# A decoder layer on one core: routines for projections, row spreads and head steps, and the calls of four engines in another order

## The chip, the cores and the metric

The kernel runs on one core of one Trainium2 chip. The metric is the device time of the program in microseconds (us), the median of several executions. The engines are named as in the profile: PE is the matrix engine (PEld its weight loads), DVE the vector engine, ACT the scalar engine with its function tables, POOL the general engine, SP the engine that issues most DMAs. Each engine runs its own list of instructions in order; semaphores tie the lists together.

## What is computed

Two sequences of 256 tokens with 128 channels go through a decoder layer with normalisation after each part. The reference, cut to its core:

```python
# 1. self attention, 16 heads of 8 channels, causal
qkv = x @ w_qkv.T                          # q, k: rope, then rmsnorm over the head's 8 channels
attn = softmax(where(causal, q @ k.T * 8**-0.5, -inf))
x1 = layernorm(x + (attn @ v) @ w_out.T)
# 2. cross attention both ways with a context of 512 tokens, one head of 128 channels
char2sub = softmax(Qc @ Ks.T * s) @ Vs     # 256 x 512
sub2char = interp(softmax(Qs @ Kc.T * s) @ Vc)   # 512 x 256, then pairs averaged to 256
gate = sigmoid([char2sub, sub2char] @ Wg.T + bg)
x2 = layernorm(x1 + gate * char2sub + (1 - gate) * sub2char)
# 3. mixture of 8 experts, the top 2 by a router; every expert is computed
y = sum_e linear_e(gelu(gate_a_e(x2)) * gate_b_e(x2 * weight_e))
out = layernorm(x2 + y)
```

## The kernel before, in words

The work is written engine by engine as routines that each wait on semaphores and issue a few instructions; below the routines every engine has a list of calls written out by hand, and that list is the order of its work. `b` is the batch (0 or 1), `i` is q or k (0 or 1), `m` is one of the 32 heads of both batches, `n` one of 32 halves of an expert, `e` an expert.

- **Start.** PE runs 8 matmuls on a tile of zeros (`warm`), waits for the inputs, and projects q and k of each batch (`project(i, b)`). ACT squares the result (`square`, L391), PE averages the squares within each head (`mean_squares`), ACT makes the reciprocal root of it with a logarithm and an exponential (`rstd_of`, L397 and L398), DVE rotates and normalises (`rotate`, `normalise`). The result is cut into three bf16 pieces (`piece0`, L403, and `piece1`, L408, on ACT; `piece2` on DVE and POOL). For the first heads PE spreads the pieces into rows by a selection matmul (`rows(p)`), and ACT (L422, L423) and DVE copy them out (`rows_out(p)`); the next `rows` waits for both copies. The other heads get their rows through DMAs.
- **Heads.** For each head: `scores(m)` on PE, `maxes(m)` on DVE (mask and negated maximum, L692), `exps(m)` on ACT (L430, twice), `transposes(m)` on PE (L1140), `trans_out(m)` on DVE, or on ACT for every fourth head, and `values(m)` on PE, which also sums the exponentials. Four heads can be under way. After the 16 heads of a batch `sums(b)` on ACT takes the reciprocal of the sums, again as a logarithm and an exponential (L450 to L452), `attn_norm(b)` on DVE applies it, and `attn_out(b)` on PE projects.
- **Cross attention, gate.** `ctx_k`, `ctx_q`, `ctx_v`, `qk_char`, `v_char`, `s1`, `s2`, `pt1`, `pt2`, `c2s_mm`, `s2c_mm`, `gate_mm`, `mix_t` on PE, with their counterparts on ACT and DVE. Batch 0 is worked in between the heads of batch 1. `gate_of(b)` takes a hyperbolic tangent.
- **Experts.** `spread(m)`, `gate_a(n)`, `gate_b(n)`, `down(n)` on PE, `gelu(n)` and `x2c_hi_of` on ACT, `acts_of(n)`, `scaled`, `x2c_lo_of` on DVE. `split_weights(e)` on POOL cuts the weights in two parts.

ACT holds one set of functions at a time. The kernel before loads four sets in five places by hand: one that has logarithm and exponential at the very start (`natural_log_exp_and_others`), and later the set with hyperbolic tangent and exponential, and the set with gelu. Where an activation's function is not in the set that is loaded, the build puts a load ahead of it by itself; the kernel before has no such place.

Of the kernel before, what the change touches and what calls it, by code (L numbers as in the profile page):

```python
# [14 lines left out]
P = 128  # L15
# [28 lines left out]
def post_norm_decoder(nc, xT, x_tok, ctxT, w_qkv, w_out, w_x, small, gating, linear, const_f, const_b, out):  # L44
# [8 lines left out]
    with ctx:  # L53
# [248 lines left out]
        def _(pool):  # L302
# [53 lines left out]
            for m in range(0, 2):  # L356
                split_weights(m)
            rs_norm(0, 0)
            for m in range(2, 8):
                split_weights(m)  # L360
# [10 lines left out]
        def _(act):  # L371
# [67 lines left out]
            def heads(first, last):  # L439
                for m in range(first, last):  # L440
                    if m < 2 * NR - 2 and m % 2 == 0:
                        rows_out(m // 2 + 1)
                    if m >= 2 and (m - 2) % 4 == 3:
                        trans_out(m - 2)
                    exps(m)
# [77 lines left out]
            rstd_of(1, 1)  # L523
            rows_out(0)
            heads(0, 2)
            piece0(0, 1)
            piece0(1, 1)
            heads(2, 4)
            piece1(0, 1)
            piece1(1, 1)  # L530
            heads(4, H)
            exps(16)
            exps(17)
            trans_out(15)
            exps(18)
            exps(19)
            ctx_k_out(0)
            sums(0)
            exps(20)
            ctx_v_out(0)  # L540
            trans_out(19)
            for m in range(21, 25):
                exps(m)
            trans_out(23)
            for m in range(25, 28):
                exps(m)
            v_out(0)
            for m in range(28, 31):
                exps(m)
            exp1(0)  # L550
            exp2(0)
            trans_out(27)
            exps(31)
            exp1(1)
            exp2(1)
            ctx_k_out(1)
            pt1_out(0)
            trans_out(31)
            pt1_out(1)
            sums(1)  # L560
            c2s_out(0)
            ctx_v_out(1)
            table(tanh_set)
# [7 lines left out]
            exp2(3)  # L571
            pt1_out(3)
            route(0)
            c2s_out(1)
            x2c_hi_of(0)
            gate_of(1)
            x2c_hi_of(1)
            table(gelu_set)
            gelu(0)
            x2c_hi_of(2)  # L580
            gelu(1)
            gelu(2)
            x2c_hi_of(3)
            gelu(3)
            x2c_hi_of(4)
            gelu(4)
            gelu(5)
            x2c_hi_of(5)
            gelu(6)
            gelu(7)  # L590
            x2_hi_of(1)
            x2c_hi_of(6)
            for n in range(8, 11):
                gelu(n)
            table(tanh_set)
            route(1)
            x2c_hi_of(7)
            table(gelu_set)
            for n in range(11, 14):
                gelu(n)  # L600
            x2c_hi_of(8)
# [3 lines left out]
            gelu(16)  # L605
            x2c_hi_of(10)
            for n in range(17, 20):
                gelu(n)
            for n in range(20, B * E * HT):
                if n % HT == 0 and n // HT + 1 < B * E:  # L610
                    x2c_hi_of(n // HT + 1)
                gelu(n)
# [3 lines left out]
        def _(dve):  # L616
# [86 lines left out]
            def heads(first, last):  # L703
                for m in range(first, last):
                    if m < 2 * NR - 2 and m % 2 == 0:
                        rows_out(m // 2 + 1)
                    if m < M:
                        maxes(m)
                    if m >= 2 and (m - 2) % 4 != 3:
                        trans_out(m - 2)  # L710
# [174 lines left out]
            def ffn(first, last):  # L885
                for n in range(first, last):
                    acts_of(n)
                    if n % HT == 1 and n // HT + 2 < B * E:
                        scaled(n // HT + 2)
                    if n % HT == 0 and n // HT + 1 < B * E:  # L890
                        x2c_lo_of(n // HT + 1)
# [6 lines left out]
            normalise(0, 0)  # L898
            normalise(1, 0)
            rest1(0)  # L900
            rotate(0, 1)
            piece2(0)
            rotate(1, 1)
            rows_out(0)
            v_in(0)
            heads(0, 1)
            v_in(1)
            heads(1, 2)
            normalise(0, 1)
            normalise(1, 1)  # L910
            heads(2, 3)
            rest1(1)
            heads(3, 5)
            piece2(1)
            heads(5, H)
            maxes(16)
            maxes(17)
            trans_out(14)
            maxes(18)
            maxes(19)  # L920
# [3 lines left out]
            ctx_q_out(0)  # L924
            attn_norm(0)
            trans_out(18)
            maxes(21)
            norm1_in(0)
            maxes(22)
            maxes(23)  # L930
            trans_out(20)
            trans_out(21)
            maxes(24)
            trans_out(22)
            x1_out(0)
            for m in range(25, 28):
                maxes(m)
            xT_out(0, 0)
            trans_out(24)
            trans_out(25)  # L940
            maxes(28)
            trans_out(26)
            maxes(29)
            maxes(30)
            qk_out(0)
            max1(0)
            max2(0)
            p1_norm(0)
            maxes(31)
            max1(1)  # L950
            max2(1)
            trans_out(28)
            p1_norm(1)
            trans_out(29)
            pairs(0)
            trans_out(30)
            pt2_out(0)
            attn_norm(1)
# [614 lines left out]
```

## Time and profile before

| What | Before |
|---|---|
| Median of three runs | 156.73 us (156.59 to 157.85) |
| Span of the profiled execution, first to last instruction | 153.4 us |
| What lies around the span (median less span) | 3.3 us |
| PE busy | 136.2 us, 89% |
| DVE busy | 111.1 us, 72% |
| ACT busy | 80.1 us, 52% |
| Mean granted TensorE clock | 0.952 |

The profiled execution's own device time is not listed apart from its span, so sums are made on the span and carried over to the median with the 3.3 us around it. A busy share is an average over stages that differ; the tables of the next sections give them by stretch.

### The profile page before, as it was taken

How to read it: one execution, taken by the hardware profiler on the slowest of the kernel's cores; microseconds unless marked ns; L12 is line 12 of the kernel's file. 1: busy time of each engine (PE TensorE's matmuls, PEld its weight loads, DVE VectorE, ACT ScalarE, POOL GpSimd, SP SyncE). 2: the span in 40 equal slices, each digit the busy share in tenths (PEclk: the TensorE clock that was granted, in tenths of full speed). 3: DMA queues.
4: the chain of work that ended last, by engine and by line, in shares of the span. 5: the costliest groups of instructions: out<-in, count | busy, mean ns of one | idle time of the engine just before them, and what ended most of it. 6: DMA issues, size and time to landing. Idle time of an engine off the chain costs nothing.

```text
span 153.4 us, 2837 instructions
## 1 busy us (share of the span) xinstructions
PE 136.2 (89%) x870; PEld 111.9 (73%) x870; DVE 111.1 (72%) x393; ACT 80.1 (52%) x203; POOL 36.6 (24%) x60
## 2 busy tenths in 40 slices
PE   6983789999999989999998778887999999999950
PEld 2572456999988979769974357656899899898940
DVE  5898495598897999696277998678589747555551
ACT  3247487577898638496417373073438534343310
POOL 8973012000081499700020410006000000200002
PEclk9999955699999999999999999996999999999998
DMA  5940233249922013000000000000000000000000
GB/s 154 411 190 26 51 89 94 64 117 205 402 98 108 2 68 141 0 0 0 0 2 4 2 0 0 0 0 0 6 0 0 2 4 0 34 0 0 4 0 34
DMA packets 7350, 8.87 MB, mean 58 GB/s; under 512 B 872, under 2 KB 5288, under 8 KB 7208
## 3 DMA queue, kind: packets, MB, share of 16 engines
q1 hardware_dynamic: 6904, 7.83, 16.1%
q10 hardware_dynamic: 432, 0.87, 1.6%
q8 instruction: 7, 0.11, 0.3%
q14 instruction: 7, 0.06, 0.1%
HBM read 7.55 MB, written 1.15 MB: 57 GB/s over the span
## 4 chain that ended last, share of the span: by engine, by line
PE 74%; DVE 11%; issue 5%; ACT 4%; DMA 3%; POOLq 0%; DVEq 0%; POOL 0%; ACTq 0%
PE psum L1041 64%; PE psum L1140 7%; DMA sm_s<-small 3%; DVE arena L641 2%; DVE x L734 1%; DVE stats L724 1%; PE psum L1177 1%; PE psum L1220 1%; DVE pre L722 1%; DVE probsT L877 1%; DVE probs L692 1%; ACT VP L471 1%; ACT piece L403 1%; ACT probs L510 1%; ACT Q L423 1%
## 5 line engine op out<-in xcount | busy, mean ns | idle before, releaser
L430 ACT ACTIVATE probs<-probs,nmax 128x128 f32<-128x128 f32 x64 | 24.9, 446 | 7.9 <-DVE nmax L692 7.8
L1041 PE MATMUL psum<-probsT,VP 128*128 128x128 f32 (+1 forms) x128 | 27.1, 343 | 0.0
L1041 PEld LDWEIGHTS psum<-probsT,VP 128*128 128x128 f32 x128 | 22.7, 201 | 2.3 <-issue 0.4
L692 DVE CUSTOM_DVE_ANT_0 probs<-cf,psum 128x128 f32<-128x128 f32 x64 | 19.6, 349 | 3.9 <-PE psum L1041 3.4
L510 ACT ACTIVATE probs<-psum 128x256 f32<-128x256 f32 x32 | 12.0, 384 | 17.8 <-PE psum L1041 17.6
L338 POOL TENSOR_SCALAR sd<-mv 128x2 f32<-128x2 f32 x6 | 1.3, 220 | 82.6 <-DVE mv L727 82.6
L1041 PE MATMUL psum<-lin_s,probsT 128*128 128x128 f32 x128 | 19.8, 291 | 0.7 <-DVE probsT L877 0.7
L877 DVE TENSOR_TENSOR probsT<-psum,probs 128x256 f32<-128x256 f32 x32 | 12.7, 419 | 9.7 <-ACT probs L510 8.6
L1041 PEld LDWEIGHTS psum<-lin_s,probsT 128*128 128x128 f32 x128 | 16.9, 199 | 1.8 <-DVE probsT L877 1.0
L1140 PE MATMUL psum<-cf,probs 128*128 128x128 f32 x96 | 16.8, 292 | 0.0
L701 DVE COPY probsT<-psum 128x384 f32<-128x384 f32 x24 | 13.1, 552 | 0.3 <-PE psum L1140 0.2
L1140 PEld LDWEIGHTS psum<-cf,probs 128*128 128x128 f32 x96 | 11.6, 152 | 2.1 <-issue 1.6
L503 ACT ACTIVATE x2c_hi<-Q 128x256 fp32r<-128x256 f32 x16 | 6.6, 413 | 10.9 <-DVE Q L859 10.8
L1041 PE MATMUL psum<-x_hi,gat_hi 128*128 128x256 f32 x32 | 11.1, 347 | 1.0 <-DVE probsT L877 1.0
L1041 PE MATMUL psum<-K,Q 128*128 128x256 bf16 x64 | 10.3, 260 | 0.5 <-DVE nmax L692 0.5
L345 POOL TENSOR_TENSOR gat_lo<-piece,gat_hi 128x512 fp32r<-128x512 f32 x8 | 10.3, 1285 | 0.6
L1041 PE MATMUL psum<-x2c_hi,gat_hi 128*128 128x256 f32 x32 | 9.7, 304 | 0.0
L859 DVE TENSOR_TENSOR Q<-x2T,psum 128x256 f32<-128x256 f32 x16 | 6.6, 415 | 4.0 <-PE psum L1041 4.0
L1041 PE MATMUL psum<-x_lo,gat_hi 128*128 128x256 f32 x32 | 9.1, 285 | 0.0
L1041 PE MATMUL psum<-x_hi,gat_lo 128*128 128x256 f32 x32 | 9.1, 284 | 0.0
L1041 PE MATMUL psum<-x2c_hi,gat_lo 128*128 128x256 f32 x32 | 9.0, 280 | 0.0
L1041 PE MATMUL psum<-x2c_lo,gat_hi 128*128 128x256 f32 x32 | 9.0, 280 | 0.0
(159 smaller groups left out, 285.8 us busy)
## 6 DMA issues: line engine op xcount, KB each, us to landing
piece<-gating SPq DMA_DIRECT2D x8, 256.0 KB, 2.7
lin_s<-linear SPq DMA_DIRECT2D x1, 1024.0 KB, 6.5
cb<-const_b SPq DMA_DIRECT2D x1, 672.0 KB, 8.0
cf<-const_f SPq DMA_DIRECT2D x1, 544.0 KB, 4.8
ctxT_s<-ctxT SPq DMA_DIRECT2D x1, 512.0 KB, 6.8
wx_s<-w_x ACTq DMA_DIRECT2D x1, 512.0 KB, 7.4
k_rows<-piece SPq DMA_DIRECT2D x6, 64.0 KB, 2.1
K<-k_rows SPq DMA_DIRECT2D x2, 192.0 KB, 4.3
```

What stands on the lines that cost most here:

```text
L345: nc.gpsimd.tensor_tensor(gat_lo[:, e, :], raw[:, e % 3, :], gat_hi[:, e, :].bitcast(F32), ALU.subtract).then_inc(S["w_split"], 1)
L403: A(piece[:, i, 0, c], qkn[:, i, c], ACT.Copy).then_inc(S["p0"], 1)
L430: ins = A(p, p, ACT.Exp, scale=-1.0, bias=nmax[:, m, t:t + 1])
L503: A(x2c_hi[:, m % RING, :], x2c[:, m % RING, :], ACT.Copy).then_inc(S["x2c_hi_done"], 1)
L510: A(gl[:, n % 4, :], banks[FBANKS[n % 3]][:, 0:T], ACT.Gelu_apprx_tanh).then_inc(S["gl_done"], 1)
L641: V.tensor_tensor(rot_s[:, i, c], own[:, T:2 * T], constf("sin"), ALU.mult)
L692: ins = V.tensor_tensor_reduce(out=probs[:, m % 4, cols], in0=mask[:, P * (1 - t):], in1=score_bank(m)[:, cols], scale=1.0, scalar=FORBIDD ...
L701: V.tensor_copy(probsT[:, m % 4, :], trans_bank(m)[:, 0:BLOCKS * P]).then_inc(S["t_done_v"], 1)
L859: V.tensor_tensor(x2c[:, m % RING, :], x2T[:, b * T:(b + 1) * T], banks[SPREAD][:, 0:T], ALU.mult).then_inc(S["x2c_done"], 1)
L877: V.tensor_tensor(acts[:, n % 4, :], banks[FBANKS[n % 3]][:, T:2 * T], gl[:, n % 4, :], ALU.mult).then_inc(S["act_done"], 1)
L1041: return nc.tensor.matmul(out, lhsT, rhs, start=start, stop=stop, **kw)
L1140: ins = nc.tensor.transpose(trans_bank(m)[:, i * P:(i + 1) * P], probs[:, m % 4, i * P:(i + 1) * P], ident)
```

## The change

No operation of the computation is added or taken away, and no tile or bank is moved. The block helpers `heads` and `ffn` are gone and their loops are written out as calls; the projection of v, the six matmuls on `warm` in the middle of the start, and the waits for inputs became part of routines (`v_project`, `keep_warm`, the first `project`, the first `mean_squares`, the first `rows`). The calls on PE, ACT, DVE and POOL stand in another order nearly throughout. The explicit loads of ACT's function sets are other ones too. The core of the diff (the long lists are cut to the places spoken of here):

```diff
@@ POOL
-            for m in range(0, 2):
-                split_weights(m)
+            for n in range(0, 5):
+                split_weights(n)
             rs_norm(0, 0)
@@ ACT
+            table('exp_and_others')
+            table('gelu_apprx_tanh_and_others')
+            table('gelu_apprx_tanh_and_others')
             square(0, 0)
             square(1, 0)
+            table('exp_and_others')
             rstd_of(0, 0)
             rstd_of(1, 0)
             piece0(0, 0)
+            square(0, 1)
+            square(1, 1)
             piece0(1, 0)
-            square(0, 1)
+            rstd_of(0, 1)
             piece1(0, 0)
-            square(1, 1)
             piece1(1, 0)
-            rstd_of(0, 1)
             rstd_of(1, 1)
+            piece0(0, 1)
             rows_out(0)
...
             ctx_v_out(1)
-            table(tanh_set)
             gate_of(0)
...
             gate_of(1)
-            x2c_hi_of(1)
-            table(gelu_set)
-            gelu(0)
...
-            table(tanh_set)
             route(1)
-            x2c_hi_of(7)
-            table(gelu_set)
             for n in range(11, 14):
                 gelu(n)
@@ PE
-            project(0, 0)
-            project(1, 0)
-            pe.wait_ge(S["in_cf"], 16)
-            mean_squares(0, 0)
-            mean_squares(1, 0)
-            project(0, 1)
+            def keep_warm():
+                for _ in range(6):
+                    mm(banks[3][:, 0:480], warm[:, 0:P], warm[:, 0:480])
...
-            for _ in range(6):
-                mm(banks[3][:, 0:480], warm[:, 0:P], warm[:, 0:480])
-            pe.wait_ge(S["p2q"], 1)
-            pe.wait_ge(S["p2k"], 1)
+            keep_warm()
+            project(0, 0)
+            project(1, 0)
+            project(0, 1)
+            mean_squares(0, 0)
+            mean_squares(1, 0)
+            project(1, 1)
+            v_project()
+            mean_squares(0, 1)
+            mean_squares(1, 1)
             rows(0)
-            heads(0, H)
+            rows(1)
+            scores(0)
+            scores(1)
+            rows(2)
...
             pt1(1)
-            values(31)
             pt2(0)
+            attn_out(1)
             c2s_mm(0)
-            attn_out(1)
             s2c_mm(0)
...
-            ffn(20, B * E * HT)
-            down(B * E * HT - 1)
...
+            gate_a(31)
+            gate_b(31)
+            for n in range(27, 32):
+                down(n)
```

In the built program ACT has 5 table loads before and 19 after. The first place is ACT's start; L391 is `square`, L397 and L398 the logarithm and the exponential of `rstd_of`, `arena` holds their tiles. One piece of the difference:

```order
+L505 ACT_TABLE_LOAD
+L506 ACT_TABLE_LOAD
 L391 ACTIVATE arena<-psum 128x256 x2
+L510 ACT_TABLE_LOAD
+L397 ACT_TABLE_LOAD
 L397 ACTIVATE arena<-psum,eps_rms 128x256
+L398 ACT_TABLE_LOAD
 L398 ACTIVATE arena<-arena 128x256
+L397 ACT_TABLE_LOAD
 L397 ACTIVATE arena<-psum,eps_rms 128x256
+L398 ACT_TABLE_LOAD
 L398 ACTIVATE arena<-arena 128x256
```

Each logarithm and each exponential that follows one now has a load ahead of it; the second pair of `rstd_of` calls, a little later, has four more of the same kind.

The second place is PE's start, before the change:

```order
L1041 MATMUL psum<-warm 128x512 x8
L1041 MATMUL psum<-xT_s,wqkv_s 128x256 x4
L1041 MATMUL psum<-arena,cf 128x256 x2
L1041 MATMUL psum<-xT_s,wqkv_s 128x256 x4
L1041 MATMUL psum<-wqkv_s,xT_s 128x128 x4
L1041 MATMUL psum<-arena,cf 128x256 x2
L1041 MATMUL psum<-warm 128x480 x6
L1041 MATMUL psum<-piece,cb 128x256 x12
```

and after it (the helper's line is L1082 there):

```order
L1082 MATMUL psum<-warm 128x512 x8
L1082 MATMUL psum<-warm 128x480 x6
L1082 MATMUL psum<-xT_s,wqkv_s 128x256 x6
L1082 MATMUL psum<-arena,cf 128x256 x2
L1082 MATMUL psum<-xT_s,wqkv_s 128x256 x2
L1082 MATMUL psum<-wqkv_s,xT_s 128x128 x4
L1082 MATMUL psum<-arena,cf 128x256 x2
L1082 MATMUL psum<-piece,cb 128x256 x12
```

The six matmuls on `warm` moved from just ahead of the row spreads to ahead of the first projection, and a third projection stands ahead of the first averages.

The third place is ACT around `sums(0)` after the change (L443 and L444 are its logarithms, L445 its exponential, L416 is `ctx_v_out(0)`, L430 the exponentials of the heads):

```order
L416 ACTIVATE Vs<-psum 128x512
L430 ACTIVATE probs<-probs,nmax 128x128
L430 ACTIVATE probs<-probs,nmax 128x256
L443 ACT_TABLE_LOAD
L443 ACTIVATE x2T<-psum 64x256
L444 ACTIVATE x2T<-psum 64x256
L445 ACT_TABLE_LOAD
L445 ACTIVATE x2<-x2T 128x256
L430 ACTIVATE probs<-probs,nmax 128x128
L430 ACTIVATE probs<-probs,nmax 128x256
```

Two loads stand in `sums(0)` that were not there, and `sums(1)` has the same two.

## Rows read from the trace of the kernel before

**Rows 1.** The page: ACT's busy time, and busy tenths and clock in 40 slices.

```profile
PE 136.2 (89%) x870; PEld 111.9 (73%) x870; DVE 111.1 (72%) x393; ACT 80.1 (52%) x203; POOL 36.6 (24%) x60
...
ACT  3247487577898638496417373073438534343310
...
PEclk9999955699999999999999999996999999999998
```

**Rows 2.** ACT's groups by line: count, busy us, mean ns, idle before.

```profile
L397 ACT ACTIVATE arena<-psum,eps_rms 128x256 f32<-128x256 f32 x4 | 1.9, 466 | 0.9 <-PE psum L1041 0.9
L398 ACT ACTIVATE arena<-arena 128x256 f32<-128x256 f32 x4 | 1.7, 417 | 0.1
...
L403 ACT ACTIVATE piece<-arena 128x256 bf16<-128x256 f32 x4 | 1.5, 409 | 2.3 <-DVE arena L650 2.3
...
L422 ACT ACTIVATE Q<-psum 64x256 bf16<-64x256 f32 x4 | 1.5, 378 | 2.9 <-PE psum L1041 2.8
...
L382 ACT ACT_TABLE_LOAD x1 | 1.3, 1283 | 0.7 <-PEq L1566 0.7
```

**Rows 3.** ACT's instructions in order of time around one table load.

```profile
115.42 1.09 ACT L510 ACTIVATE probs<-psum 128x256 f32<-128x256 f32 x3 [1.76 <-PE psum L1041]
116.52 1.28 ACT L595 ACT_TABLE_LOAD   x1
117.82 0.49 ACT L493 ACTIVATE ex<-shift,rr 128x8 f32<-128x8 f32 x2
```

**Rows 4.** PE and ACT in order of time at the start.

```profile
1.17 3.60 PE L1041 MATMUL psum<-warm 128*128 128x512 bf16 x8 [1.17 <-DVE warm L626]
...
4.65 2.46 PE L1041 MATMUL psum<-xT_s,wqkv_s 128*128 128x256 f32 x8
...
7.15 0.39 ACT L391 ACTIVATE arena<-psum 128x256 f32<-128x256 f32 x1 [0.41 <-PE psum L1041]
...
15.07 1.38 PE L1041 MATMUL psum<-warm 128*128 128x480 bf16 x6
...
17.24 0.38 ACT L422 ACTIVATE Q<-psum 64x256 bf16<-64x256 f32 x1 [1.05 <-PE psum L1041]
...
19.75 1.46 PE L1041 MATMUL psum<-piece,cb 32*128 32x256 bf16 x6 [0.42 <-ACT Q L423]
...
26.30 0.38 ACT L422 ACTIVATE Q<-psum 64x256 bf16<-64x256 f32 x1 [0.86 <-PE psum L1041]
...
27.41 0.80 ACT L430 ACTIVATE probs<-probs,nmax 128x128 f32<-128x128 f32 x2 [0.34 <-DVE nmax L692]
```

**Rows 5.** Busy time by stretch: length, PE, PEld, DVE, ACT, POOL, clock, DMA.

```profile
20.00:28.00 8.00, 7.98 (x34) 5.49 (x33) 6.14 (x29) 6.45 (x18) 1.34 (x2) 0.50 0.36 97
28.00:80.00 52.00, 51.48 (x352) 45.09 (x351) 40.26 (x166) 33.62 (x88) 16.36 (x20) 0.99 0.29 87
80.00:108.00 28.00, 22.60 (x118) 16.63 (x117) 22.61 (x79) 12.61 (x31) 5.44 (x13) 0.94 0.00 1
104.00:108.00 4.00, 3.31 (x13) 2.89 (x14) 2.99 (x11) 0.77 (x3) 2.85 (x6) 0.58 0.00 0
108.00:148.00 40.00, 39.35 (x309) 35.98 (x309) 25.38 (x84) 18.41 (x46) 0.93 (x2) 1.00 0.02 5
```

**Rows 6.** The chain that ended last: one head on PE.

```profile
36.22 0.33 PE psum L1140 x3
36.55 0.82 PE psum L1041 x6
```

**Rows 7.** ACT and DVE in order of time around both `sums`.

```profile
46.71 0.38 ACT L450 ACTIVATE x2T<-psum 64x256 f32<-64x256 f32 x1 [0.20 <-PE psum L1041]
...
73.85 0.38 ACT L450 ACTIVATE x2T<-psum 64x256 f32<-64x256 f32 x1
...
76.20 0.41 DVE L715 TENSOR_TENSOR attnT<-psum,x 64x256 f32<-64x256 f32 x1
```

**Rows 8.** PE at its last matmul, with its wait.

```profile
147.58 0.71 PE L1041 MATMUL psum<-lin_s,probsT 128*128 128x128 f32 x4 [0.42 <-DVE probsT L877]
```

More of the change, by code:

```diff
@@ L605, in _ @@
             gelu(16)
+            gelu(17)
             x2c_hi_of(10)
-            for n in range(17, 20):
-                gelu(n)
-            for n in range(20, B * E * HT):
-                if n % HT == 0 and n // HT + 1 < B * E:
-                    x2c_hi_of(n // HT + 1)
+            gelu(18)
+            gelu(19)
+            x2c_hi_of(11)
+            gelu(20)
+            gelu(21)
+            x2c_hi_of(12)
+            for n in range(22, 25):
+                gelu(n)
+            x2c_hi_of(13)
+            gelu(25)
+            gelu(26)
+            x2c_hi_of(14)
+            gelu(27)
+            x2c_hi_of(15)
+            for n in range(28, 32):
                 gelu(n)
@@ L1152, in values @@
                    skip_group_check=True).then_inc(S["pv_done"], 1)
-            def heads(first, last):
-                for m in range(first, last):
-                    if m < 2 * NR - 2 and m % 2 == 0:
-                        rows(m // 2 + 1)
-                    if m < M:
-                        scores(m)
-                    if 2 <= m < M + 2:
-                        transposes(m - 2)
-                    if m >= 3:
-                        values(m - 3)
             def attn_out(b):
@@ L1319, in down @@
                 ins.then_inc(S["out_mm"], 1)
-            def ffn(first, last):
-                for n in range(first, last):
-                    gate_a(n)
-                    gate_b(n)
-                    if n % HT == 1 and n // HT + 2 < B * E:
-                        spread(n // HT + 2)
-                    if n >= 1:
-                        down(n - 1)
-            for _ in range(6):
-                mm(banks[3][:, 0:480], warm[:, 0:P], warm[:, 0:480])
-            pe.wait_ge(S["p2q"], 1)
@@ new lines, in _ @@
+            scores(3)
+            transposes(0)
+            rows(3)
+            scores(4)
+            transposes(1)
+            values(0)
+            transposes(2)
+            scores(5)
+            scores(6)
+            values(1)
+            transposes(3)
+            scores(7)
+            values(2)
+            transposes(4)
+            values(3)
+            transposes(5)
+            scores(8)
+            scores(9)
+            values(4)
+            transposes(6)
+            scores(10)
@@ new lines, in _ @@
+            values(5)
+            scores(11)
+            transposes(7)
+            values(6)
+            transposes(8)
+            values(7)
+            transposes(9)
+            values(8)
+            scores(12)
+            scores(13)
+            transposes(10)
+            values(9)
+            transposes(11)
+            scores(14)
+            scores(15)
+            values(10)
+            transposes(12)
+            values(11)
+            transposes(13)
+            ctx_k(0)
+            transposes(14)
@@ L1422, in _ @@
             c2s_mm(1)
+            comb_t(0)
             pt2(1)
-            comb_t(0)
+            gate_a(2)
+            spread(0)
+            gate_a(0)
+            gate_a(1)
             s2c_mm(1)
-            spread(0)
-            for n in range(0, 3):
-                gate_a(n)
-            gate_mm(1)
             spread(1)
@@ L1432, in _ @@
             gate_b(1)
+            gate_mm(1)
             spread(2)
-            mix_t(1)
+            down(0)
+            down(1)
             gate_b(2)
             spread(3)
+            gate_a(4)
             gate_a(3)
-            down(0)
-            down(1)
+            mix_t(1)
+            gate_b(3)
+            gate_a(5)
+            gate_b(4)
+            gate_b(5)
+            down(2)
             spread(4)
-            gate_a(4)
-            gate_a(5)
-            for n in range(3, 6):
-                gate_b(n)
+            down(3)
@@ new lines, in _ @@
+            down(17)
+            down(18)
+            gate_a(20)
+            gate_b(20)
+            down(19)
+            gate_b(21)
+            spread(12)
+            gate_a(22)
+            gate_b(22)
+            gate_a(23)
+            gate_b(23)
+            gate_a(24)
+            gate_b(24)
+            spread(13)
+            down(20)
+            gate_a(25)
+            gate_b(25)
+            gate_a(26)
+            down(21)
+            gate_b(26)
+            down(22)
+            down(23)
```

435 lines of the change are left out of this document (242 added, 193 removed).

## The prediction

> **What bounds the kernel now.** I read the stretches first, then the chain of waits, then ACT's groups. From 28 to 80 us PE is busy for 51.48 of 52 us and from 108 to 148 for 39.35 of 40 us [rows 5]: there only PE's own work counts, and an order of calls can give back no more than 0.52 and 0.65 us. The idle time of PE lies elsewhere: 5.40 us between 80 and 108 us (28.00 less 22.60), and the start. In the start PE waits for a chain in which ACT has a share. ACT is busy 52% of the span and only two to four tenths in the first three slices [rows 1], so it looks like an engine with room. That is the average that misleads here, because what the change puts on ACT stands in the few places where the others wait for it.
>
> **Table loads at the start.** The order of the built program shows 14 loads more. What it takes on a busy ACT is seen at L595: the activations before it end at 116.51 (115.42 + 1.09) and the next begins at 117.82 [rows 3], so a switch costs 1.31 us from end to begin. I take 1.3.
>
> The Trainium skill ("ScalarE: Activation LUTs", section "What ACT_TABLE_LOAD costs") adds a drain of about 1.38 us to each load, 2.66 us a switch. By rows 3 the trace does not agree: the gap is 1.31 us.
>
> The two loads ahead of `square` fall into ACT's idle time and cost nothing. From there on I walk ACT's list. PE first: the six matmuls of `keep_warm` now stand between the 8 warm ones and the first projection. They take 1.38 us at the clock they had at 15.07, and 3.60 / 8 x 480 / 512 x 6 = 2.5 us at the rate of the first eight [rows 4]. I take 2.0, so the projections begin near 6.65 instead of 4.65. Since the last part of a projection runs at the faster rate by then, the second square, which ended at 7.54 before (7.15 + 0.39, rows 4), ends near 8.7. From here ACT goes without a wait: the useless load of L510 and 8 loads in the four pairs (9 x 1.3 = 11.7), four logarithms and four exponentials (4 x 0.47 + 4 x 0.42 = 3.5), and two squares, three `piece0` and two `piece1` at 0.37 net of overlap (2.6) [rows 2, 4]. That makes 8.7 + 17.8 = 26.5 for the end of `piece0(0, 1)`, and `rows_out(0)` begins there. It began at 17.24 before [rows 4]: 9.3 us later. The averages, normalising and `piece2` of the other engines, the spread `rows(0)` (ready near 25) and the pieces' DMAs all lie beside this chain.
>
> Part of this comes back. The next three spreads are a loop of `rows` on PE and two copies on ACT. Before, `piece0`, `piece1` and four head exponentials stood in between; after, some of these are done or come later. Walking it with 1.3 us for a spread at the lower clock (1.46 us busy with its end at 19.75, rows 4), 0.78 for two copies (2 x 0.38 and the gap) and 0.8 for `exps`, I get `rows_out(3)` at 33.9 against 26.30, 7.6 later, and `exps(4)` 8 later than 27.41 [rows 4]. PE is worse off: between the third spread and that point it did 8 us of gapless work at half clock (7.98 of 8.00 us at 0.50, that is 1.2 GHz, rows 5), and the same work now starts near 29.75 instead of 19.75, 10 us later. When the clock rises is the open point. Before, it fell after pauses of PE near 18 us and came back after 28; now PE pauses for most of 10 to 27 us, and the matmuls that bridged a pause at 15.07 are gone from there. If it returns as late after the spreads resume as it did before, the shift is 10; if it returns within the 3.4 us that it needed in the dip of 104 to 108 us (clock 0.58 over 4 us, rows 5), PE catches up and ACT's 7 to 8 remains. **I take 9.0, with ends 7 and 10.** The stage behind is bound by PE, with nothing to absorb it.
>
> **Loads in the sums.** `sums(0)` has two logarithms, a load, an exponential, and a load ahead of them which itself waits for nothing, so it can run while ACT waits for the last `values` of the batch (ACT waited 0.20 us there before, at 46.71, rows 7). Behind it in ACT's queue stand `exps(20)` and the rest, on which `transposes(20)` waits. From the end of `values(15)`: 0.38 + 0.39 + 1.3 + 0.42 + 0.8 = 3.3 us to `exps(20)`. PE has meanwhile two transposes (0.33 each), three scores (0.17 each) and two `values` (0.65 each), by rows 6 where a head's 0.82 are `values` and scores: 2.5 us of cover. Difference 0.8, plus a little of the first load: **1.0, ends 0 and 2.6**, the latter if both loads count in full. `sums(1)`: its inner load makes `attn_norm(1)` ready at 76.4 if the logarithms start at 73.85 as before; before, `attn_norm(1)` began at 76.20 [rows 7], held back by `pt2_out(0)`, which now stands behind it. `attn_out(1)` is also moved ahead of `c2s_mm(0)`, whose work then fills the wait for the norm. **0.1, ends -0.3 and 1.3.** If the cover of `pt1` and `pt2` work is gone the full load shows.
>
> **The middle, 80 to 108 us.** The load ahead of `gate_of(0)` is gone, but the tanh waits for a `gate_mm(0)` that now comes after `x_t(0, 1)` and `ctx_v(1)`, so the load's 1.3 us were beside other work before and give nothing. `x1_out(1)` no longer stands behind `s2c_out` and `ctx_q_out` (0.4 earlier), and `qk_out(1)` stands behind a later `mix(0)` (0.7 later). The first gelu's load is automatic and may run in ACT's wait for `gates_mm`. **0, ends -1 and +1.** POOL now has five splits instead of two ahead of `rs_norm(0, 0)`, but `attn_out(0)`, from which the norm gets its input, stands behind three more `values` (some 2.6 us of PE's list), and the weights' DMAs shift with the start; I put this at nothing inside the same ends.
>
> **Experts and tail.** PE's work is the same. What an order can win is the pauses of the first gates and the dip of the clock at 104 to 108 [rows 5], about 2 us at best; the new order puts `down(0)` and `down(1)` early, where they wait for gelu and product of their own gates, which can lose about as much. **-0.5, ends -2 and +1.5.** At the end five `down` calls now stand behind the last gate; four of them (about 0.36 each) cover the gelu and the product (0.4 each), for which PE waited 0.42 before its last matmuls [rows 8]. **-0.4.**
>
> **Sum.** 9.0 + 1.0 + 0.1 + 0 - 0.5 - 0.4 = 9.2 us. The profiled span goes from 153.4 to 162.6, and with the 3.3 us around it the time is 165.9; on the median, 156.73 + 9.2 = 165.9 us. All low ends together give 7 + 0 - 0.3 - 1 - 2 - 0.4 = 3.3 (160.0), all high ends 10 + 2.6 + 1.3 + 1 + 1.5 - 0.4 = 16.0 (172.7).
>
> **Rivals.**
> - *The clock returns early and the order wins in the middle.* Half of PE's 5.40 idle us (2.7) and the dip (1.5) come back, and the start costs 7: about 156.7 + 7 + 0.6 - 4.2 - 0.4 = 159.7, so 158.5 to 162. For it: PE is idle there and the lists of PE and ACT were both rearranged. Against it: the chain there runs through DVE and ACT one after the other, DVE is busy for 22.61 of 28 us [rows 5]. Chance 0.14.
> - *ACT's delays cascade.* ACT needs 0.8 to 0.9 us of each head's 1.15 [rows 6]; after a late `sums(0)` it catches up slowly, and each fourth head waits for its copy too. With the high ends of sums, clock and experts: 169 to 173. Chance 0.13.
> - *A switch between dependent activations costs double*, since the logarithm must have written before its table is replaced: another 1.28 us on the 11 loads on the path (9 at the start, one in each `sums`), 14 us, 180. Against it, rows 3, though the activations there do not depend on each other. Chance 0.04. This is the result to which the drain on the skill's page "ScalarE: Activation LUTs" points.
> - *Faster.* The loads carry no wait for data, so if ACT's queue let them run ahead, all would fall into the idle time of the start, where ACT is busy two to four tenths [rows 1], and only the rearranged middle would show: 156.7 - 2.7 - 1.5 - 0.4 = about 152. It decides from the point where ACT has more idle time ahead of `rows_out(0)` than the 11.7 us of loads; before, it had about 9 us there (the first four slices of rows 1, 3.8 us each, 3, 2, 4 and 7 tenths busy), much of it in front of the squares. Chance 0.03.
> - *No change*: the start's shift is absorbed because the DMAs and not ACT set when heads 8 and up can run. The DMAs hang on the same pieces and shift too. Chance 0.03.
>
> **How the numbers follow.** The forecast, 162 to 169, has 0.63; with the rivals that makes 1. The range 160 to 171 leaves out the double switch, no change and faster (0.10) and the outer parts of two rivals (about 0.1). A measurement of this kernel can tell about 1% from no change. Faster by over 1%: 0.03; within 1%: 0.03; slower by over 1%: 0.94.
>
> **What the profile after would show.** ACT near gapless from 8.7 to 26.5 us with nine loads of 1.28, `rows_out(0)` near 26.5, low clock until some 37 us, then a gapless PE as before but some 9 us later; a wait of PE for `exps(20)` of about 1 us; idle time of 80 to 108 us moved to 90 to 117 but about as long; no wait before PE's last matmuls. The prediction is wrong if loads overlap with anything, if a switch costs clearly more than 1.3 us, or if the clock's low stretch is much shorter or longer than the 10 us of before.

## The result

The kernel after takes 164.0 us (median of 4, 163.09 to 164.42), the kernel before 156.66 us (median of 4, 155.3 to 157.85). The ratio is 1.048, with a 95% interval of 1.041 to 1.056: 7.3 us slower. The profiled span is 162.4 us, against 153.4 before. Here and below a median is of all executions of a kernel, and a ratio is of those within 1.5% of its fastest, against executions of the kernel before that ran beside it.

The two differences, 7.3 in the medians and 9.0 in the spans, need a word. Each run lists its span beside its time, and the rest is 1.7 to 1.9 us in all of them (164.23 less 162.4 here). So the profile of before is of an execution of 155.3 us, the shortest of the four, and not of the median; the 3.3 us that stands ahead as "around the span" mixed two executions. A second profile of the kernel before, below, is of 156.93 us with a span of 155.1.

The page of after: busy times, then the tenths of ACT and the clock in 40 slices.

```profile
PE 137.2 (84%) x870; PEld 112.8 (69%) x870; DVE 111.9 (69%) x393; ACT 97.9 (60%) x217; POOL 36.4 (22%) x60
...
ACT  7399997857785995469592136524544756353500
...
PEclk9998555569999999999996999996999999999999
```

PE, DVE and POOL do what they did. ACT has 17.8 us more (97.9 less 80.1, rows 1), and 14 loads of 1.283 make 18.0. It is full in the slices three to six, where it was at four to eight tenths before, and the low clock now begins in the fourth slice.

ACT in order of time at the start (start, length, line, operation; in brackets the idle time before and its end), against rows 3 and 4:

```profile
7.77 0.38 ACT L391 ACTIVATE arena<-psum 128x256 f32<-128x256 f32 x1 [0.48 <-PE psum L1082]
8.17 1.28 ACT L510 ACT_TABLE_LOAD   x1
9.46 1.28 ACT L397 ACT_TABLE_LOAD   x1
10.75 0.47 ACT L397 ACTIVATE arena<-psum,eps_rms 128x256 f32<-128x256 f32 x1
11.24 1.28 ACT L398 ACT_TABLE_LOAD   x1
12.54 0.42 ACT L398 ACTIVATE arena<-arena 128x256 f32<-128x256 f32 x1
12.97 1.28 ACT L397 ACT_TABLE_LOAD   x1
...
24.84 0.42 ACT L398 ACTIVATE arena<-arena 128x256 f32<-128x256 f32 x1
25.16 0.40 ACT L403 ACTIVATE piece<-arena 128x256 bf16<-128x256 f32 x1
25.47 0.36 ACT L422 ACTIVATE Q<-psum 64x256 bf16<-64x256 f32 x1
```

There is hardly any idle time in it (ACT is busy for 17.75 us of the 18 up to 26, below). A switch between two activations that depend on each other costs 1.32 us: the logarithm ends at 11.22 (10.75 + 0.47) and the exponential begins at 12.54. `rows_out(0)` (the first L422) begins at 25.47; in [rows 4] it was 17.24.

The same place in PE's list, and the two waits that the loads in the sums leave there:

```profile
17.09 1.22 PE L1082 MATMUL psum<-arena,cf 128*128 128x256 f32 x2 [5.88 <-ACT arena L391]
21.28 1.19 PE L1082 MATMUL psum<-arena,cf 128*128 128x256 f32 x2 [2.96 <-ACT arena L398]
...
26.28 1.46 PE L1082 MATMUL psum<-piece,cb 32*128 32x256 bf16 x6 [2.21 <-ACT Q L423]
...
60.05 0.55 PE L1182 MATMUL psum<-cf,probs 128*128 128x128 f32 x3 [1.42 <-ACT probs L430]
...
86.81 1.19 PE L1082 MATMUL psum<-wout_s,attnT 128*128 128x128 f32 x4 [1.43 <-DVE attnT L724]
```

PE waits 5.88 and 2.96 us for ACT in the start. At 60.05 it waits for `exps(20)` behind `sums(0)`, at 86.81 for `attn_norm(1)` behind `sums(1)`. The stretches of after, with the columns of rows 5:

```profile
8.00:26.00 18.00, 7.05 (x29) 4.46 (x27) 10.25 (x29) 17.75 (x27) 3.96 (x13) 0.69 0.15 51
15.00:35.00 20.00, 12.46 (x49) 7.16 (x50) 11.54 (x42) 17.47 (x36) 2.67 (x4) 0.50 0.22 58
...
87.00:91.00 4.00, 4.00 (x14) 3.45 (x15) 2.06 (x8) 0.17 (x1) 0.94 (x2) 0.62 0.01 2
...
108.00:114.00 6.00, 6.00 (x32) 4.69 (x32) 2.14 (x5) 1.70 (x2) 0.00 (x0) 0.72 0.00 0
...
118.00:156.00 38.00, 38.00 (x304) 34.93 (x303) 28.48 (x94) 19.22 (x47) 3.79 (x8) 1.00 0.02 5
```

The clock is at its lower level (1.2 GHz) from 15 to 35 us, 20 us against some 10 before (from 19 to 29 us there; rows 5 have 8 of them). But PE waits for much of the first part of it: of the 20 us it is busy for 12.46. The clock is low a second time around 88 us, from the end of the pause that PE leaves at 86.81, and a third time from 111 to 114; before had one such dip behind the start, at 104 to 108. From 118 to 156 us PE has no idle time at all; before it had 0.65 us in 40.

### The profile page after: what moved, and what is told of

It reads as the page before. It is cut to its first block, busy times and chain, and to the rows that moved or that the text cites. A ratio compares the mean times of both kernels' runs of the same rounds, so it can differ in the third digit from the quotient of the medians.

```text
span 162.4 us, 2850 instructions
## 1 busy us (share of the span) xinstructions
PE 137.2 (84%) x870; PEld 112.8 (69%) x870; DVE 111.9 (69%) x393; ACT 97.9 (60%) x217; POOL 36.4 (22%) x60
## 4 chain that ended last, share of the span: by engine, by line
PE 65%; ACT 18%; DVE 10%; issue 4%; POOLq 0%; DVEq 0%; POOL 0%
PE psum L1082 59%; PE psum L1182 6%; ACT L397 3%; ACT L398 2%; ACT L445 2%; ACT L443 2%; ACT probs L430 1%; DVE x L742 1%; ACT arena L397 1%; ACT arena L398 1%; DVE VP L770 1%; ACT L510 1%; DVE nm L758 1%; ACT arena L391 1%; ACT piece L403 1%
## 5 line engine op out<-in xcount | busy, mean ns | idle before, releaser
L430 ACT ACTIVATE probs<-probs,nmax 128x128 f32<-128x128 f32 x64 | 24.5, 445 | 7.3 <-DVE nmax L708 7.0
L1082 PE MATMUL psum<-probsT,VP 128*128 128x128 f32 (+1 forms) x128 | 26.1, 338 | 0.0
L1082 PEld LDWEIGHTS psum<-probsT,VP 128*128 128x128 f32 x128 | 21.8, 195 | 2.4 <-issue 0.5
L503 ACT ACTIVATE probs<-psum 128x256 f32<-128x256 f32 x32 | 11.9, 383 | 14.6 <-PE psum L1082 13.7
L1082 PE MATMUL psum<-lin_s,probsT 128*128 128x128 f32 x128 | 17.6, 280 | 0.0
L1182 PE MATMUL psum<-cf,probs 128*128 128x128 f32 x96 | 16.1, 286 | 1.4 <-ACT probs L430 1.4
L1082 PEld LDWEIGHTS psum<-lin_s,probsT 128*128 128x128 f32 x128 | 15.6, 191 | 0.7
L1182 PEld LDWEIGHTS psum<-cf,probs 128*128 128x128 f32 x96 | 11.9, 150 | 3.7 <-ACT probs L430 1.9
L1082 PE MATMUL psum<-x_hi,gat_hi 128*128 128x256 f32 x32 | 11.0, 344 | 0.0
L1082 PE MATMUL psum<-arena,cf 128*128 128x256 f32 x8 | 3.4, 542 | 8.8 <-ACT arena L391 5.9
L1082 PE MATMUL psum<-K,Q 128*128 128x256 bf16 x64 | 9.9, 264 | 0.0
L1082 PE MATMUL psum<-x2c_hi,gat_hi 128*128 128x256 f32 x32 | 9.5, 297 | 0.0
L344 POOL CAST gat_hi<-piece 128x512 fp32r<-128x512 f32 x8 | 4.9, 612 | 20.5 <-DMA piece<-gating 20.5
L1082 PE MATMUL psum<-x_lo,gat_hi 128*128 128x256 f32 x32 | 9.2, 288 | 0.0
L1082 PE MATMUL psum<-x_hi,gat_lo 128*128 128x256 f32 x32 | 9.2, 288 | 0.0
L1082 PE MATMUL psum<-x2c_lo,gat_hi 128*128 128x256 f32 x32 | 8.9, 279 | 0.0
```

What stands on the lines that cost most here:

```text
L344: link(nc.gpsimd.tensor_copy(gat_hi[:, e, :], raw[:, e % 3, :]))
L430: ins = A(p, p, ACT.Exp, scale=-1.0, bias=nmax[:, m, t:t + 1])
L503: A(gl[:, n % 4, :], banks[FBANKS[n % 3]][:, 0:T], ACT.Gelu_apprx_tanh).then_inc(S["gl_done"], 1)
L1082: return nc.tensor.matmul(out, lhsT, rhs, start=start, stop=stop, **kw)
L1182: ins = nc.tensor.transpose(trans_bank(m)[:, i * P:(i + 1) * P], probs[:, m % 4, i * P:(i + 1) * P], ident)
```

## The experiments

Ten more kernels were run, and the kernel before once more. The times in brackets behind a median are the lowest and the highest. "The one-set kernel" is the first of them.

The runs came in three groups, and the median of the kernel before was 156.77 us beside the first (one set, loads in before, loads in the sums, bridges in after), 155.76 beside the second (warm matmuls, old end of the experts, bridges in the one-set kernel, the kernel before again) and 155.81 beside the third (the rest). So a difference between kernels of different groups is uncertain by about 1 us.

### The loads without the order, and the order without the loads

**One set.** The order of after, and the set with logarithm and exponential left in place, 5 loads:

```diff
-            table('exp_and_others')
-            table('gelu_apprx_tanh_and_others')
-            table('gelu_apprx_tanh_and_others')
             square(0, 0)
             square(1, 0)
-            table('exp_and_others')
             rstd_of(0, 0)
```

> The kernel after, with its four loads by hand ahead of rstd_of taken out, so that the set with logarithm and exponential loaded first serves the start and both sums (5 loads instead of 19); the order of all calls stays. Theory A (the loads cost the time): the start's shift of 7.7 us and the 1.7 us at the sums go, 164.0 - 9.4 = 154.6, so 153.5 to 156.5; PE starts the second spread near 18 us. Theory B (the order of the start and the middle costs a good part, the loads are partly beside it): 158 to 161.

Measured: 154.31 us (153.37 to 154.76), ratio to before 0.984 (0.978 to 0.990). Theory A holds. With its loads put right the new order is 2.4 us faster than before, so the loads cost 9.7 us (164.0 less 154.3) and hid a gain. One load of this kernel stands where after has none: the set in use when `gate_of(0)` comes lacks the hyperbolic tangent (in after, `sums(1)` had just loaded one that has it), and DVE waits 1.84 us for its result (0.99 in after). So the 9.7 us are net of that.

```profile
81.98 1.28 ACT L476 ACT_TABLE_LOAD   x1
...
83.86 0.43 DVE L794 SCALAR_TENSOR_TENSOR VP<-res,arena 128x256 f32<-128x256 f32 x1 [1.84 <-ACT res L476]
```

**Loads in before.** The other corner, the order of before with the loads of after:

```diff
-            table(tanh_set)
...
-            table(gelu_set)
...
+            table('exp_and_others')
+            table('gelu_apprx_tanh_and_others')
+            table('gelu_apprx_tanh_and_others')
             square(0, 0)
             square(1, 0)
+            table('exp_and_others')
             rstd_of(0, 0)
```

> The kernel before in its own order, with the loads of the kernel after (19 loads). Theory A: the start shifts by 7 to 9 us and sums(0) and sums(1) by 1 to 2 together, so 156.7 + 8.5 to 10.5 = 165 to 167, more than the kernel after, whose order wins some 2 to 3 us in the experts. Theory B: the loads alone cost only 4 to 5 us, 160 to 162.

Measured: 168.21 us (168.03 to 169.8), ratio 1.076 (1.069 to 1.083). The loads cost 11.4 us in the old order, and the result is 1.2 above the upper end of what was expected. With the loads the new order is worth 4.2 us (168.21 less 164.0), without them 2.4. One stretch of this kernel:

```profile
14.00:40.00 26.00, 17.79 (x65) 10.40 (x66) 12.60 (x49) 19.55 (x40) 2.85 (x4) 0.50 0.17 45
```

The lower clock lasts at least 26 us here, against 20 in after. That the longer stretch is what makes the loads dearer in this order is likely, but no run shows it by itself.

**Loads in the sums alone.** The one-set kernel with one line that brings back the loads of both sums, 8 loads:

```diff
             exps(19)
+            table('natural_log')
             sums(0)
```

> As the one-set kernel, with the set natural_log loaded by hand ahead of sums(0), so that both sums have their two loads as in the kernel after, and the start has none (8 loads). Theory A: 1.5 to 2.5 us above the one-set kernel, with PE's wait of 1.4 us for exps(20) and its wait for attn_norm(1) both back. Theory B (these waits would be there without the loads, from the order): within 0.7 us of it.

Measured: 155.06 us (154.98 to 155.86), 0.75 above the one-set kernel. Both waits are back in the same size as in after:

```profile
PE psum L1079 <- DVE attnT L721: 1.4, 1, 1.4
PE psum L1179 <- ACT probs L430: 1.4, 1, 1.4
```

The expectation was off in size, not in the waits; one reason is that the load ahead of `gate_of(0)` is gone again in this kernel, and the bridged pair below has another. This kernel also isolates the start, since it differs from after in nothing but the eleven loads of the start. `rows_out(0)`, and the last norm's first operation on DVE:

```profile
17.13 0.38 ACT L422 ACTIVATE Q<-psum 64x256 bf16<-64x256 f32 x1 [0.35 <-PE psum L1079]
...
148.97 0.42 DVE L727 TENSOR_TENSOR pre<-psum,x 128x256 f32<-128x256 f32 x1 [1.29 <-PE psum L1079]
```

and the latter in after:

```profile
157.34 0.42 DVE L730 TENSOR_TENSOR pre<-psum,x 128x256 f32<-128x256 f32 x1 [1.29 <-PE psum L1082]
```

25.47 less 17.13 is 8.34 us, and 157.34 less 148.97 is 8.37 us. In this pair of profiles nothing behind the start gave any of it back or added to it. By medians the start is 8.9 us (164.0 less 155.06); the profile of the kernel with loads in the sums alone is of its longest execution.

### The order's own parts

**Warm matmuls where they were.** The one-set kernel with `keep_warm()` ahead of `rows(0)`:

```diff
-            keep_warm()
             project(0, 0)
...
+            keep_warm()
             rows(0)
             rows(1)
```

> The one-set kernel with the six keep_warm matmuls back where the kernel before had them, ahead of rows(0). Theory A (their place is nearly neutral: ahead of the projections they delay the squares by 1 us, but DVE and POOL set the pieces anyway): within 0.7 us of the one-set kernel, 153.6 to 155.0, with the clock falling later than at 15 us. Theory B (the move was a gain of the new order, part of its 2.4 us): 155.3 or more.

Measured: 153.13 us (150.87 to 153.97), ratio 0.973 (0.964 to 0.983). All its executions lie below the one-set median, by 0.3 to 3.4 us, but in another group, and the intervals of the ratios overlap (0.978 to 0.990 for the one-set kernel). Nothing suggests that the move of these six matmuls won anything. Theory B falls; the median also lies 0.5 below what Theory A allowed. The clock fell at 18 us, not at 15.

**The old order for the last 12 expert halves:**

```diff
-            gate_a(21)
             down(17)
             down(18)
...
+            for n in range(20, 32):
+                gate_a(n)
+                gate_b(n)
+                if n % HT == 1 and n // HT + 2 < B * E:
+                    spread(n // HT + 2)
+                down(n - 1)
+            down(31)
```

> The one-set kernel with the last 12 halves of experts (n from 20) in the order of the kernel before on PE, ACT and DVE. If the tail is what the new order wins there: 0.4 to 0.6 us above the one-set kernel, with PE waiting some 0.4 us ahead of its last matmuls again; if the whole gain of 2.4 us sat in the experts' new order: 2 us above it.

Measured: 154.66 us (154.25 to 155.75, 9 runs), 0.35 above the one-set kernel, with intervals that overlap (0.988 to 0.996 against 0.978 to 0.990). By the ratios it would be 1.3 us, since the kernels are of different groups. The wait at the end is back:

```profile
146.99 0.71 PE L1055 MATMUL psum<-lin_s,probsT 128*128 128x128 f32 x4 [0.45 <-DVE probsT L871]
```

That fits the 0.4 of the tail and speaks against the end of the experts as the place of the whole gain, without ruling it out.

### The clock

**Bridges in after.** 58 more matmuls on the zero tile in PE's pauses of the start:

```diff
             v_project()
+            keep_warm(28)
             mean_squares(0, 1)
+            keep_warm(15)
             mean_squares(1, 1)
+            keep_warm(5)
             rows(0)
+            pe.wait_ge(S['rot_done'], 3)
+            for _ in range(10):
+                mm(banks[2][:, 0:480], warm[:, 0:P], warm[:, 0:480])
             rows(1)
```

> The kernel after with 58 more matmuls on the zero tile in PE's pauses of the start (28, 15, 5 and 10), so that the clock does not fall before the spreads. If the low clock from 14 to 35 us makes 1 to 3 us of the start's shift (PE bound behind it): 161 to 163, clock 1.00 throughout the start. If ACT's loads alone set the start and PE catches up anyway: no change, 163.5 to 164.5.

Measured: 164.64 us (160.8 to 166.65), which settles nothing by itself: its executions lie 6 us apart. The profile is of one of the longer ones.

```profile
12.00:29.00 17.00, 15.48 (x83) 7.50 (x80) 8.62 (x30) 16.57 (x30) 2.15 (x4) 1.00 0.11 30
29.00:37.00 8.00, 8.00 (x42) 6.04 (x39) 5.68 (x28) 5.07 (x14) 0.53 (x1) 0.57 0.32 84
```

The full clock held to 29 us, and then fell for all that, with PE busy for 8.00 of 8 us behind it. In this profile the bridges won nothing: the logarithms of `sums(1)` begin at 83.23 us, against 83.28 in after. In after the first 13 us of the low stretch, up to the third spread at 28.59, hold pauses of PE for ACT, and the bridges raised the clock there only. The 1.7 us by which this profile is longer come later: its third low stretch lasts from 108 to 115 us, against 111 to 114 in after. The mean clock of the run with 160.8 us was 0.975, at 163.3 us 0.964, and at 165.98 and 166.65 us 0.943 and 0.944.

**Bridges in the one-set kernel**, 17 matmuls at the same places (4, 5, 4, 4):

> The one-set kernel with 17 more matmuls on the zero tile in PE's pauses of the start (4, 5, 4, 4). If the low clock from 15 to 29 us costs, as PE is bound behind it: 1 to 3 us less, 151.5 to 153.3, clock 1.00 until the spreads are through. If the clock falls during the spreads all the same, as it did at 29 us with the bridges in the kernel after: within 1 us of the one-set kernel.

Measured: 149.5 us (149.15 to 151.23), ratio 0.959 (0.953 to 0.964): 4.8 us below the one-set kernel by the medians, 4.0 by the ratios (the groups differ) and 3.3 by the profiles (149.4 against 152.7 us); more than expected by each. In these rows the clock column is the third from the right:

```profile
12.00:22.00 10.00, 8.98 (x57) 4.74 (x56) 9.29 (x38) 8.75 (x25) 2.69 (x4) 1.00 0.18 46
22.00:26.00 4.00, 4.00 (x21) 3.52 (x19) 2.81 (x13) 2.75 (x8) 0.00 (x0) 0.57 0.35 95
94.00:101.00 7.00, 7.00 (x27) 5.58 (x27) 1.88 (x4) 1.70 (x2) 0.00 (x0) 0.52 0.00 0
```

and the one-set kernel without bridges, in its two low stretches:

```profile
16.00:29.00 13.00, 12.03 (x53) 7.87 (x52) 8.80 (x38) 8.19 (x22) 1.34 (x2) 0.50 0.30 81
97.00:105.00 8.00, 8.00 (x36) 6.50 (x36) 2.87 (x6) 1.97 (x3) 0.00 (x0) 0.57 0.00 0
```

The first low stretch went from 13 us to under 4. The second, some 7 us long, is still there, and PE is full in it.

**Bridges in both places**: the same kernel with 19 more ahead of `mix_t(0)`, `s2(2)`, `x_t(1, 0)`, `c2s_mm(1)`, `comb_t(0)` and `pt2(1)` (6, 1, 2, 3, 5, 2), on bank 4, which is free there.

> The kernel with one set and a bridged start, with 19 more matmuls on the zero tile in PE's pauses of the middle (6, 1, 2, 3, 5, 2). If the second low stretch (93 to 101 us there, half clock) costs what the row times say, some 2 to 3 us: 146.5 to 148.5. If the clock falls in the middle whatever fills it, or the chain through DVE hides it: within 1 us of 149.5.

Measured: 148.13 us (146.99 to 150.11), ratio 0.947 (0.941 to 0.953). This is the fastest kernel of the study, 1.4 us below the one bridged in the start alone, though the executions of the two overlap. In the profile, which is of its longest execution, the clock is full throughout the middle (it was low from 57 to 61 us, among the heads):

```profile
80.00:110.00 30.00, 29.35 (x174) 21.47 (x173) 24.23 (x84) 15.50 (x39) 5.04 (x12) 1.00 0.00 1
```

**The loads of the sums again, in the bridged kernel**: this kernel with `table('natural_log')` ahead of `sums(0)`.

> The kernel bridged in both places, with natural_log loaded by hand ahead of sums(0), so that both sums have their loads. With the clock out of play, the waits for exps(20) and attn_norm(1) (1.4 us each in the kernel after) should cost what they show on the last norm: 1.5 to 3 us above the kernel bridged in both places. If the middle absorbs the second wait, 0.7 to 1.5 us.

Measured: 149.97 us (148.94 to 151.42), 1.8 above (ratio 0.959 with 0.952 to 0.965, against 0.947 with 0.941 to 0.953), and 1.5 above if only the executions of the ratios are taken. So the sums' loads cost 1.5 to 1.8 us here. The clock was not out of play, as was meant: it fell from 75 to 78 us, again from the end of PE's wait for `attn_norm(1)`, and `c2s_mm(0)` behind it ran at the lower level:

```profile
75.22 1.20 PE L1079 MATMUL psum<-wout_s,attnT 128*128 128x128 f32 x4 [1.43 <-DVE attnT L721]
76.21 2.96 PE L1079 MATMUL psum<-arena,Vs 128*128 128x256 f32 x8
```

And the figure is net of the load ahead of `gate_of(0)`, which only the kernel without loads in its sums has. Between the two unbridged kernels the difference was only 0.75. There the one without these loads had a longer second low stretch (about 7 us from 98, above); in the profiles it is 2.9 us ahead in the middle (the first `x2T` copy at 89.35 against 92.25) and 1.4 ahead at the end.

**Bridges in before**: 17 at the same places of its start (8, 5, and 4 behind the first spread).

> The kernel before with 17 more matmuls on the zero tile in PE's pauses of the start (8, 5, 4). Theory A (the new order and the clock are separate things): it gains 3 to 5 us like the new order with one set did, 152 to 153.5, and stays 2 to 3 us above the bridged new order of 149.5. Theory B (the new order's 2.4 us was only a better clock in the start): it comes within 1 us of 149.5.

Measured: 155.04 us (150.88 to 155.67). Three executions lie at 154.8 to 155.7 with a mean clock of 0.960 to 0.965, one at 150.88 with 0.987. In the profile the bridges held the clock, which fell behind them:

```profile
12.00:23.00 11.00, 9.69 (x57) 5.06 (x55) 8.36 (x34) 7.50 (x22) 1.85 (x3) 1.00 0.21 56
24.00:31.00 7.00, 7.00 (x33) 5.43 (x32) 3.30 (x15) 4.34 (x12) 0.67 (x1) 0.54 0.33 84
```

Neither theory is settled by it: three executions lie 5.3 to 6.2 us above the bridged new order, more than A allowed, and the fourth 1.4 above it, more than B allowed. What stays of the order's 2.4 us when the clock is the same in both is open.

**Before once more:**

> The kernel before once more, for a second profile of it: its first one has a span 1 to 2 us below the other executions. If the difference lies in the clock, the low stretches together are longer here by 2 to 4 us and every wait is the same.

Measured: 156.93 us, span 155.1, mean clock 0.942 (0.952 in the first profile).

```profile
14.00:18.00 4.00, 3.44 (x9) 1.47 (x10) 1.89 (x4) 1.31 (x3) 0.52 (x1) 0.57 0.19 50
21.00:32.00 11.00, 10.68 (x47) 7.85 (x48) 7.61 (x37) 7.82 (x22) 1.34 (x2) 0.53 0.30 80
```

It has a low stretch from 14 to 18 us that the first profile does not have, and `rows_out(0)` begins at 18.80, not 17.24. The clock makes that difference: PE's last averages and the six warm matmuls begin at the same time or half a microsecond later than in the first profile, and take 1.19 and 2.46 us here, against 0.67 and 1.38.

```profile
14.56 1.19 PE L1041 MATMUL psum<-arena,cf 128*128 128x256 f32 x2 [1.14 <-ACT arena L398]
15.54 2.46 PE L1041 MATMUL psum<-warm 128*128 128x480 bf16 x6
```

Behind it the distance stays: 1.69 us at `sums(0)` (46.71 against 48.40), 1.67 at the first `x2T` copy (88.69 against 90.36), 1.7 in the spans. So the very same kernel differs by 1.7 us between these two profiles with the moments at which the clock falls. All executions together lie 2.5 us apart.

## Why the prediction was right, and where it missed

**The mechanism and the place** were right: four pairs of logarithm and exponential, each with two loads, on an ACT that the others wait for. The one-set kernel gives 9.7 us back, and the kernel with loads in the sums alone shows that the start is 8.9 of them (predicted 9.0). The walk of ACT's list gave `rows_out(0)` at 26.5; it was at 25.47, since the second square ended at 8.15 instead of 8.7 (the 14 warm matmuls ahead of it took 4.83 us instead of 5.6) and the rest of ACT's list took 17.3 us instead of 17.8.

**The price of a switch** was right: 1.31 us predicted, 1.32 measured between dependent activations. The rival that it costs double there is gone with that row. The Trainium skill ("ScalarE: Activation LUTs", section "What ACT_TABLE_LOAD costs") gives 1283 ns for the load, which the trace has to the nanosecond, and 1380 ns for a drain behind it. The trace does not agree with the second: the whole switch took 1.32 us.

**PE's catch-up**: the step took 9.0 between 7 (clock returns early) and 10 (late). The third spread, put near 29.75, began at 28.59 (19.75 before). The clock returned near 35 us, some 7 us later, and against the kernel with loads in the sums alone the shift is 8.34 from `rows_out(0)` to the end. The median's 8.9 holds 0.6 that the pair of profiles does not show. One sign that the prediction named for its being wrong did come: a low stretch "much shorter or longer than the 10 us of before" (it was 20). It was the wrong sign to choose, since the first 13 us of that stretch lie where PE waits for ACT anyway, and only the last 7 slow work that PE does without a pause; its own "low clock until some 37 us" was near.

**The sums**: predicted 1.0 + 0.1, with the waits for `exps(20)` and `attn_norm(1)`. The first wait was 1.42 us. For the second, 0.1 was a miss: PE waited 1.43, because its cover, `pt1(1)` and `pt2(0)`, was 2.3 us (83.06 to 85.4) against 3.6 of ACT and DVE, and the old wait by `pt2_out(0)` was no measure of that. Together the two cost 1.5 to 1.8 us in the bridged kernel and 0.75 without bridges, in both less what the load ahead of `gate_of(0)` costs.

**The middle**: predicted 0, ends -1 and +1. In the profiles the shift grows from 10.1 at the norm's input behind `attn_out(1)` (77.98 to 88.11) to 11.9 at `qk_out(1)` (83.99 to 95.91), 1.8 more. The step that failed is "`c2s_mm(0)`'s work then fills the wait for the norm": the clock fell at the end of the 1.43 us pause, the eight matmuls of `c2s_mm(0)` took 2.99 us instead of 1.95, and `x_t(0, 1)` came late behind them. In the one-set kernel, with full clock, they took 1.89. The first line is of after, the second of the one-set kernel:

```profile
87.80 2.99 PE L1082 MATMUL psum<-arena,Vs 128*128 128x256 f32 x8
...
76.61 1.89 PE L1078 MATMUL psum<-arena,Vs 128*128 128x256 f32 x8
```

By these durations the clock has 1.1 of the 1.8 us (an estimate, no run has the pause without the low clock). The other 0.7 is what the prediction gave to the later `mix(0)`; the 0.4 that it set against it did not come, since `x_t(0, 1)` waited for PE's list and not for the norm. The one-set kernel cannot show the 1.1: from the norm's input to `qk_out(1)` it takes 7.79 us (76.88 to 84.67), like after (7.80, before 6.01), because its load ahead of `gate_of(0)` costs about what the low clock costs in after.

**Experts and tail**: predicted -0.9, and the shift went from 11.9 back to 9.0 there, -2.9. The tail is right in kind, its wait of 0.42 [rows 8] is gone and that is worth about 0.4 (0.35 in the experiment by medians, with the doubt said there). The rest came ahead of it, in good part around the first gates, where I put the gain of the new order at 0.5. The prediction expected PE's idle time of the middle to stay "about as long", and it did not: it was 5.40 us between 80 and 108 [rows 5], and in after

```profile
90.00:118.00 28.00, 24.44 (x129) 18.34 (x127) 20.68 (x70) 11.57 (x31) 2.72 (x7) 0.94 0.01 1
```

it is 3.56, 1.84 less; the 0.65 of the 40 us behind went to nothing. PE's waits of 0.52 and 1.00 us at 102.53 and 104.69 us of before have no counterpart in after. The term was mis-sized: as a whole the order is worth 2.4 us by the one-set kernel, and 4.2 with the loads in both, where the sum had 0.8 to 0.9. Which of the moved calls does it was not taken apart; of the two pieces that were tried the old end of the experts costs 0.4 to 1.3 us, and the old place of the warm matmuls costs nothing.

**The sum** on the span, 162.6, met 162.4 by luck, because misses cancel: the start was put 0.7 too high (9.0 for 8.34), sums and middle 2.5 too low (1.1 for 1.8 and 1.8), and the gain of experts and tail 2.0 too small (0.9 for 2.9). 2.5 less 0.7 less 2.0 is -0.2. **On the median**, 165.9 against 164.0 has another cause: the 153.4 us of the profile belonged to an execution of 155.3 us, so a shift worked out on that profile does not carry over to a median of 156.7 in full. With the 1.8 us that the runs have around their spans, 162.6 would have made 164.4.

## What to carry to other kernels

Count the table loads in the built program, not the `table` calls: naming a set that lacks one of two functions used in alternation turned one load for all pairs into two for each pair, and each is 1.3 us wherever the scalar engine is the one waited for. A busy share of 52% says nothing on that; the place does. Before a new order is judged slow, take out what it carries along: this one was 1.6% faster than the old one beside its loads. Where a chain through other engines leaves PE pauses at a start, cheap matmuls in them can be worth more than the reordering itself (4 to 4.8 us here for 17 of them), but all executions have to be compared, since such bridges did it in one kernel reliably and in two others only now and then.

## What the runs showed of the hardware that was not expected

- The granted clock falls at other moments in executions of one kernel. The kernel before has 155.3 to 157.85 us, and lists spans of 154.0 at 0.943, 155.0 at 0.942 and 156.0 at 0.932.
- It fell although pauses were bridged and PE was busy for most of the time ahead: at 29 us in the bridged kernel after (busy for 15.48 of the 17 us before), at 23 us in the bridged kernel before (9.69 of 11), at 22 us in the bridged one-set kernel (8.98 of 10), in the row spreads or shortly behind them each time.
- How long a low stretch lasts with PE full varied too: some 10 us from 19 in the kernel before (PE busy for 7.98 of 8 us in it), about 7 us from 98 in the one-set kernel, under 4 us from 22 in the bridged one. Bridges ahead of the middle removed the second stretch altogether (30 us at 1.00).
- A load of a function set that carries no wait runs while the activation behind it would still be waiting: in after the load at 81.98 ended at 83.26, and the logarithm behind it began at 83.28, when `values(31)` was done.

```profile
81.98 1.28 ACT L443 ACT_TABLE_LOAD   x1
83.28 0.38 ACT L443 ACTIVATE x2T<-psum 64x256 f32<-64x256 f32 x1
```
